# Window attention and row attention on one core: values weighed in four 64x64 tiles, and other orders of the work on each engine

### Which function is being tuned?

```python
def reference(x, ...):                      # x: (4, 64, 64, 64) float32
    x = x + _L0_conv_ref(_gn(x), ...)       # shifted 8x8 windows, 2 heads of 32, relative bias, mask
    x = x + _L1_conv_ref(_gn(x), ...)       # attention along each image row, gates by sigmoid
    return x
...
        qkv = (xw @ W_qkv + b_qkv).reshape(b, nw, p2, 3, nh, HEAD_DIM)
        sim = jnp.einsum('bwphc,bwqhc->hbwpq', q, k) * scale
        sim = sim + rel_pos[:, ri, rj][:, None, None]
        probs = jax.nn.softmax(sim, axis=-1)
        out = jnp.einsum('hbwpq,bwqhc->bwphc', probs, v)
        out = out @ W_out + b_out
...
        scores = jnp.einsum('bhik,bhjk->bhij', f, g)
        attn = jax.nn.sigmoid(scores)
        out = jnp.einsum('bhij,bhjo->bhio', attn, h)
```

### What does the change do?

The values are no longer stored in block diagonal form with zeros, but as they come, with a column of ones beside each head. A weighing that took 128 rows at once with 66 columns becomes two of 64 rows with 33 columns, in four tiles of 64x64, and both halves of a chunk are weighed in one go. The values of chunk i+2 are made before this weighing. On VectorE the normalizations stand at the head of the next turn and the residual behind the maxima; on ScalarE the output of i-1 is moved between the two exponentials. The first product of the gate stage and four statistics of the second group norm change places, and the moments of its second half are taken two turns later.

```diff
-        v_bd = [sb(f"v_bd{u}", [P, 2, WP, HEADS, 2, DS]) for u in range(V_BUFS)]
+        v_tok = [sb(f"v_tok{u}", [P, 2, WP, HEADS, DS]) for u in range(V_BUFS)]
...
-            def weigh_values(i, half):
+            def weigh_values(i):
...
-                for h in range(HEADS):
+                if i < CHUNKS - 1:
+                    pe.wait_ge(ot_moved, i) if i else pe.wait_ge(v1_moved, 2)
+                else:
+                    pe.wait_ge(o_ready, 2 * i)
+                for half in range(2):
+                    pe.wait_ge(exp_done, 2 * i + half + 1)
                     for b in range(2):
-                        for t2 in range(2):
-                            last = pe.matmul(by_window[t2 * Q:(t2 + 1) * Q, :, b, h],
-                                             probs_t[i % 2][:, half, t2 * HEADS + h, b * Q:(b + 1) * Q],
-                                             v_bd[i % V_BUFS][:, b, 2 * half + t2, h], start=True, stop=True)
+                        for h in range(HEADS):
+                            for m in range(2):
+                                for w2 in range(2):
+                                    t2, rows = (m + w2) % 2, slice(w2 * HALF, (w2 + 1) * HALF)
+                                    at = ((b * 2 + half) * HEADS + h) * DS
+                                    last = pe.matmul(o_bank[w2][t2 * Q:(t2 + 1) * Q, at:at + DS],
+                                                     probs_t[i % 2][rows, half, t2 * HEADS + h, b * Q:(b + 1) * Q],
+                                                     v_tok[i % V_BUFS][rows, b, 2 * half + t2, h], start=True, stop=True)
...
                 scores(i + 1)
+                if i:
+                    transpose_scores(i, 0)
+                    transpose_o(i - 1)
                 transpose_scores(i, 1)
                 if i:
-                    transpose_o(i - 1)
-                else:
-                    pe.wait_ge(v1_moved, 4)
+                    values(i + 2)
...
-                weigh_values(i, 0)
-                if i < CHUNKS - 3:
+                weigh_values(i)
+                if i == 0:
                     values(i + 2)
-                if i:
+                else:
...
                     project(i - 1)
-                weigh_values(i, 1)
-                if i == CHUNKS - 3:
-                    values(i + 2)
...
+            project_fg(0)
             scores(i + 1)
+            transpose_o(i - 1)
             transpose_scores(i, 0)
             transpose_scores(i, 1)
-            transpose_o(i - 1)
-            weigh_values(i, 0)
-            pe.wait_ge(params_row, PARAMS_ROW)
-            project_fg(0)
-            pe.wait_ge(ot_moved, i)
-            weigh_values(i, 1)
+            weigh_values(i)
             project(i - 1)
...
-                if i == 2:
+                if i == 4:
                     group_moments(1, 1)
...
                 if i:
+                    if i <= LATE:
+                        move_x(CHUNKS - LATE + i - 1)
+                    move_k(i + 2, 0)
                     exponentials(i, 0)
-                if 0 < i <= LATE:
-                    move_x(CHUNKS - LATE + i - 1)
-                move_k(i + 2, 0)
-                exponentials(i, 1)
+                if i == 0:
+                    move_k(i + 2, 0)
                 if i:
                     move_o(i - 1)
+                exponentials(i, 1)
...
             for i in range(CHUNKS - 1):
                 if i:
+                    normalize_o(i - 1, 0)
                     normalize_o(i - 1, 1)
+                if i in (GN_X, GN_X1):
+                    group_variance(*((0, 1) if i == GN_X else (1, 0)))
                 if 2 <= i < CHUNKS - 2:
                     x1_statistics(i - 2)
-                if i in (GN_X, GN_X1):
-                    group_variance(*((0, 1) if i == GN_X else (1, 0)))
+                if i == CHUNKS - 2:
+                    add_residual(i - 2)
                 add_bias(i + 1, 0)
+                if i == CHUNKS - 2:
+                    find_max(i + 1, 0)
                 add_bias(i + 1, 1)
-                find_max(i + 1, 0)
+                if i < CHUNKS - 2:
+                    find_max(i + 1, 0)
                 find_max(i + 1, 1)
-                normalize_o(i, 0)
-                if i == CHUNKS - 2:
-                    normalize_o(i, 1)
-                if i:
+                if 0 < i < CHUNKS - 3:
...
                     add_residual(i - 1)
...
                 finish(i)
-                if i < 2:
-                    x1_statistics(CHUNKS - 2 + i)
-                if i == 1:
+                if i < 4:
+                    x1_statistics(CHUNKS - 4 + i)
+                if i == 3:
                     group_moments(1, 1)
-                if i == 2:
+                if i == 4:
                     group_variance(1, 1)
```

More of the change, by code:

```diff
@@ L176, in shifted_window_then_row_attention @@
         o0_bank = ps("o0_bank", [P, 512])[:, :]
-        ot_bank = o1_bank
         o_bank = (o0_bank, o1_bank)
@@ L182, in shifted_window_then_row_attention, with ot_bank @@
         gn_bank = ((qk_bank[:, 0], o0_bank), (o0_bank, o0_bank))
+        def ot_bank(i):
+            return o1_bank if i != CHUNKS - 2 else qk_bank[:, 1]
         def fg_bank(i):
@@ L201, in values_bank @@
         def values_bank(i, b):
-            if i == CHUNKS - 1:
-                return qk_bank[:, b, 0:HT]
             return pt_bank[:, b, 0:HT] if i == 0 else o_bank[b][:, 0:HT] if i == 1 else s_bank[:, b, 0:HT]
@@ L213, in shifted_window_then_row_attention @@
         made = sem("made")
-        v_cleared = sem("v_cleared")
         g_cleared = sem("g_cleared")
@@ L346, in _ @@
             for u in range(V_BUFS):
-                pool.memset(v_bd[u][:], 0.0).then_inc(v_cleared, 1)
+                pool.memset(v_tok[u][:].rearrange("p b t h d -> p (b t h) d")[:, :, D:DS], 1.0).then_inc(ones_set, 1)
             for dst, src in b_qkv_in:
@@ L375, in _ @@
             pool.wait_ge(gn_scaled, 1)
-            pool.wait_ge(v_cleared, V_BUFS)
             pool.wait_ge(bias_step, BIAS_STEPS)
[L378 to L382, removed]
             for u in range(UNROLL):
@@ L520, in scores @@
                     if i >= 2:
-                        pe.wait_ge(v_moved, 2 * min(i, CHUNKS - 2))
+                        pe.wait_ge(v_moved, i)
                 pe.nop(nofuse=True)
@@ L537, in values @@
                     pe.wait_ge(xt_moved, ROWS + 4)
-                elif i == CHUNKS - 1:
-                    pe.wait_ge(q_moved, i + 1)
-                    pe.wait_ge(k_moved, HEADS * (i + 1))
                 else:
@@ L558, in transpose_scores @@
                 else:
-                    pe.wait_ge(v_moved, 2)
+                    pe.wait_ge(v_moved, 1)
                 for n in range(2 * HEADS):
@@ L563, in transpose_scores @@
                 last.then_inc(pt_done, 1)
-            def weigh_values(i, half):
+            def weigh_values(i):
                 if i == 0:
-                    pe.wait_ge(ones_set, 2 * V_BUFS)
+                    pe.wait_ge(ones_set, V_BUFS)
                 if i == 1:
-                    pe.wait_ge(v1_moved, 4)
+                    pe.wait_ge(v1_moved, 2)
                 else:
-                    pe.wait_ge(v_moved, 2 * (i if i else 1))
-                pe.wait_ge(exp_done, 2 * i + half + 1)
-                if i:
-                    pe.wait_ge(o_ready, 2 * i - 1)
-                by_window = o_bank[half][:, 0:NW * DS].rearrange("p (w2 b h d) -> p w2 b h d", w2=2, b=2, d=DS)
-                for h in range(HEADS):
-                    for b in range(2):
-                        for t2 in range(2):
-                            last = pe.matmul(by_window[t2 * Q:(t2 + 1) * Q, :, b, h],
-                                             probs_t[i % 2][:, half, t2 * HEADS + h, b * Q:(b + 1) * Q],
-                                             v_bd[i % V_BUFS][:, b, 2 * half + t2, h], start=True, stop=True)
+                    pe.wait_ge(v_moved, max(i, 1))
+                if i < CHUNKS - 1:
[4 more added lines that the diff above has]
+                    pe.wait_ge(exp_done, 2 * i + half + 1)
+                    for b in range(2):
+                        for h in range(HEADS):
[6 more added lines that the diff above has]
+                                                     v_tok[i % V_BUFS][rows, b, 2 * half + t2, h], start=True, stop=True)
                 last.then_inc(pv_done, 1)
@@ L587, in transpose_o @@
                 for b in range(2):
-                    by_window = ot_bank[:, b * HT:(b + 1) * HT].rearrange("p (i t2 w2 j) -> p w2 t2 i j", i=WS, t2=2, w2=2)
+                    by_window = ot_bank(i)[:, b * HT:(b + 1) * HT].rearrange("p (i t2 w2 j) -> p w2 t2 i j", i=WS, t2=2, w2=2)
                     for w2 in range(2):
@@ L629, in _ @@
                     transpose_x(CHUNKS - LATE + i - 1)
-                if i:
-                    transpose_scores(i, 0)
                 if i in (GN_X, GN_X1):
@@ L651, in _ @@
                     project(i - 1)
```

(72 more changed lines are left out.)

### What did one profiled run look like?

The page is one execution under the profiler, slowest core; times in us unless marked ns, Lnnn a source line. Parts: engine busy times, 40 slices in busy tenths (PEclk is TensorE's granted clock), DMA queues, the critical chain, the costliest instruction groups (busy, mean ns, idle before and its releaser), DMA issues.

```text
span 169.8 us, 8333 instructions
## 1 busy us (share of the span) xinstructions
PE 157.1 (93%) x3632; PEld 120.2 (71%) x3632; DVE 134.5 (79%) x306; ACT 113.1 (67%) x195; POOL 90.6 (53%) x171
## 2 busy tenths in 40 slices
PE   4877899999999999999999999999999999999990
PEld 4856686777678677777767776787668687877680
DVE  0457898999999797797779899799899877776751
ACT  2443889798778779779777867865844654646350
POOL 8999825843856964674485478557131653130000
PEclk9999999999999999999999999999999999999999
DMA  6996960000000000000000000000004344434434
GB/s 132 217 178 137 232 152 13 13 13 0 4 4 0 4 4 4 4 0 4 4 6 0 4 4 0 4 4 0 4 19 111 77 106 99 109 84 113 108 89 124
DMA packets 35765, 9.26 MB, mean 55 GB/s; under 512 B 35696, under 2 KB 35696, under 8 KB 35728
## 3 DMA queue, kind: packets, MB, share of 16 engines
q1 hardware_dynamic: 32768, 7.94, 21.6%
q10 hardware_dynamic: 2640, 0.66, 2.0%
q0 software_dynamic: 320, 0.12, 0.4%
HBM read 4.52 MB, written 4.19 MB: 51 GB/s over the span
## 4 chain that ended last, share of the span: by engine, by line
PE 66%; DVE 14%; SPq 5%; POOL 4%; ACT 4%; issue 3%; DMA 2%; POOLq 0%
PE s_bank L528 9%; PE pt_bank L561 8%; PE o_bank L579 8%; PE qk_bank L505 7%; SPq L297 5%; PE pt_bank L726 5%; PE o_bank L668 5%; PE pt_bank L713 4%; PE qk_bank L684 4%; PE s_bank L698 4%; PE s_bank L548 3%; PE pt_bank L606 3%; PE o_bank L590 3%; DVE scores_s L963 2%; DMA x_in<-in_x_dram 2%
## 5 line engine op out<-in xcount | busy, mean ns | idle before, releaser
L438 POOL TENSOR_TENSOR scores_s<-scores_s,row_max 128x512 f32<-128x512 f32 x32 | 32.8, 1045 | 33.9 <-DVE row_max L968 33.9
L963 DVE TENSOR_TENSOR scores_s<-s_bank,score_bias 128x512 f32<-128x512 f32 x32 | 20.7, 686 | 9.5 <-PE s_bank L528 9.3
L866 ACT ACTIVATE g_bd<-o_bank,bias_fg 32x256 f32<-32x256 f32 x30 | 14.0, 467 | 17.5 <-DVE f_bd L1000 17.1
L820 ACT ACTIVATE probs_t<-pt_bank 128x512 f32<-128x512 f32 x32 | 19.0, 596 | 7.9 <-PE pt_bank L561 7.9
L579 PEld LDWEIGHTS o_bank<-v_bd,probs_t 128*64 128x64 f32 x512 | 17.6, 137 | 8.4 <-issue 7.7
L805 ACT ACTIVATE k_bd<-qk_bank,bias_k_bd,head_mask 128x512 f32<-128x512 f32 x30 | 23.4, 784 | 0.0
L431 POOL TENSOR_SCALAR x1n<-image,rstd,shift 128x512 f32<-128x512 f32 x16 | 12.3, 772 | 19.2 <-PE qk_bank L684 19.1
L579 PE MATMUL o_bank<-v_bd,probs_t 128*64 128x66 f32 x512 | 22.1, 228 | 0.2 <-ACT o_t L825 0.2
L561 PE MATMUL pt_bank<-ident,scores_s 128*128 128x128 f32 x128 | 20.5, 285 | 0.6 <-POOL scores_s L438 0.6
L968 DVE TENSOR_REDUCE row_max<-scores_s 128x8 f32<-128x512 f32 x32 | 20.4, 676 | 0.0
L561 PEld LDWEIGHTS pt_bank<-ident,scores_s 128*128 128x128 f32 x128 | 13.6, 141 | 8.1 <-POOL scores_s L438 5.1
(11 more groups left out here) (122 smaller groups left out, 297.1 us busy)
## 6 DMA issues: line engine op xcount, KB each, us to landing
out_dram<-y_out SPq DMA_DIRECT2D x27, 128.0 KB, 2.4
x_in<-in_x_dram SPq DMA_DIRECT2D x24, 128.0 KB, 3.3
x_in<-in_x_dram ACTq DMA_DIRECT2D x4, 128.0 KB, 4.4
x_in<-in_x_dram SPq DMA_DIRECT2D x8, 64.0 KB, 2.6
out_dram<-y_out SPq DMA_DIRECT2D x8, 64.0 KB, 1.7
out_dram<-y_out ACTq DMA_DIRECT2D x1, 128.0 KB, 2.4
rel_run<-in_L_conv_rel_pos_dram POOLq DMA_DIRECT2D x4, 28.2 KB, 5.5
bias_qkv<-in_L_conv_b_qkv_dram POOLq DMA_DIRECT2D x6, 0.2 KB, 2.6
```

The source lines that it names most:

```text
L438: pool.tensor_tensor(p, p, row_max[i % 2][:, half].unsqueeze(2).to_broadcast([P, NW, Q]), ALU.subtract).then_inc(s_shifted, 1)
L820: act.activation(probs_t[i % 2][:, half].rearrange("p t q -> p (t q)"), pt_bank[:, half], ACT.Exp).then_inc(exp_done, 1)
L866: act.activation(g_bd[i % 2][f_rows], rows[g_rows], ACT.Identity, bias=bias_fg[g_rows, :]).then_inc(g_moved, 1)
L963: dve.tensor_tensor(scores_s[i % 2][:, half].rearrange("p (t2 w) k -> p t2 (w k)", t2=2), s_bank[:, half].rearrange("p (t2 x) -> p t2 x", ...
```

### What were the times without the change?

| | |
|---|---|
| time, median of 3 runs | 171.37 us (170.36 to 172.46) |
| the profiled execution | 171.57 us, span 169.8 us |
| busy share of the span | PE 93%, DVE 79%, ACT 67%, POOL 53% |
| one chunk in the steady part (68.54 to 74.50 us in the chain) | 5.96 us |
| weighing of the values (L579), all of it | 22.1 us of PE, 512 records |
| chain that ended last, by engine | PE 66%, DVE 14% |
| granted TensorE clock | 1.0 throughout |

### Faster or slower?

Slower: a run takes 5.6% more time than it did.

The changed kernel takes 180.73 us (median of 4 runs, 179.57 to 181.85) against 170.99 us: a ratio of 1.0561, 95% interval 1.0502 to 1.062. It is slower, as the point forecast had it, but by 9.7 us where 2.5 were forecast, and outside the range.

The account below looks back on a forecast made before the run. TensorE was taken to set the steady pace at 5.96 us a chunk, the change closing a VectorE loop of about 6.15. Loop +2.3, gate wait +1.3 and savings -1.2 made about +2.4: 173.5 us, 8 in 10 within 168 to 178.

Parts of the forecast that it names:

- the point forecast: Whole kernel: 173.5 us predicted for the changed kernel, slower than before.
- the range: Whole kernel: 168 to 178 us, given 8 chances in 10.
- a change within 2%: Whole kernel: time within 2% of the kernel before, chance 0.46; faster by over 2% had 0.19.
- Its own sum: Whole kernel: +2.3 for the loop, +1.3 for the gate stage's wait, -1.2 for two savings, about +2.4 us.
- the 64x64 weighing takes an estimated 0.9 us a chunk instead of 1.23: TensorE, each chunk: 64 records of about 15 ns, between 0.55 and 1.1 us; alone saving about 0.3 us.
- a loop through VectorE of 5.25 us and the weighing: Steady part: residual, normalizations, statistics, bias additions, values, projection, handing over, plus weighing: about 6.15 us a chunk against 5.96.
- over some twelve chunks that adds 2.3 us: Loop over chunks: about 6.15 us a chunk against 5.96, carried over some twelve chunks, adds 2.3 us.
- 1.3 us of wait for the later variance in the gate stage: Gate stage: second group's variance two turns (5.4 us) later turns 4.1 us of slack into about 1.3 us of wait.
- 0.6 us for a statistic: Path at 124 us: one statistics leaves it, saving 0.6 us.
- 0.6 us gained at the start by one move of the values: Start of the kernel: one values move leaves it, saving 0.6 us.
- The rival named as slower: Weighing: smaller tiles cost 64-column price, 1.1 us; 6.35 us a chunk, some 176.5 us; slower by over 2%: 0.35.

### Why the direction was right and the size wrong

The main cause: on VectorE the change puts each chunk's two normalizations behind the residual of the chunk before, the residual waits for the projection, and TensorE now runs the projection behind the whole weighing. So TensorE waits for what comes behind them. With the normalizations put ahead of the residual, and nothing else undone, the changed kernel took 172.29 us, 1.0004 of the kernel before (0.9957 to 1.0051), against 1.0561 for the change. With the projection put ahead of the weighing alone it took 175.9 us (1.0267); with residual and normalization swapped in the kernel before alone, 172.61 us (1.0013). So the loss in the loop over chunks takes both orders together, VectorE's and TensorE's.

Of the 8.1 us by which the span grew, 5.3 arise in the loop over chunks (from the scores of chunk 1 to those of chunk 14, 84.59 us instead of 79.31), and these the main cause explains: with the normalizations first that stretch took 76.35 us, and with the projection ahead of the weighing 79.75. Another 1.8 us arise in the last two chunks, and they stay for the most part with the normalizations first (16.1 us, before 14.66, changed 16.48); the equal total of that kernel is a loop 3.0 us faster than before against some 2.8 us lost elsewhere. The other 1.0 us, at the start and in the gate stage, is of the size by which these parts, with no change in them, differ from one execution to the next (0.4 and 1.0 us, with residual and normalization swapped in the loop before). In what follows a turn is one pass of the loop; a steady one has no step beside those that every chunk needs.

- Said: a slowdown, 173.5 us. The direction came true, but the forecast held a change within 2% likelier (0.46) than a slowdown of more (0.35). Its own sum gives 173.8 (171.37 + 2.4).
- Said: the 64x64 weighing takes an estimated 0.9 us a chunk instead of 1.23. It took 0.91, in part by luck: the estimate carried a trend in columns on, 34 ns for 128 and 22 ns for 64 to 15 ns for 33, from mean busy times, in which records overlap. By that measure the weighing took 17.8 ns (18.2 us for 1024 records). The better reading is a price per record in the chain: 64 records of 33 columns in 0.91 us are 14.2 ns each, and the 32 records of 64 columns of the row attention's product, 0.46 us in the chain before, 14.4 ns. The Trainium skill, TensorEngine Tiling (Array Packing), section Instruction Overhead, says a very short matmul lasts as long as one of some 60 columns. The equal price of 33 and 64 columns agrees. The 128 columns of the scores took 1.03/32 = 32 ns. Each of these records has a weight load of its own, and no run shows which of the two sets the price.
- Said: a loop through VectorE of 5.25 us and the weighing, about 6.15 us a chunk. It was 6.12 us, with the links named: residual 1.00, normalizations 1.14, statistics 0.60, bias additions 1.24, values 0.70, weighing 0.91, projection 0.53. The path was right; that the sum came so close is helped by errors that cancel (values 0.55 in the forecast, projection 0.66).
- **The step that failed: "over some twelve chunks that adds 2.3 us".** It took all turns alike. The six steady turns added 1.0 us together, which fits; the whole loop added 5.3. Four turns have another TensorE step that needs the normalized outputs of the chunk before ahead of the scores, and these outputs had moved behind the residual and, early on, behind up to three statistics. The two turns with a transpose of x waited 1.2 and 2.1 us (the first for the statistics alone, and still so with the normalizations first), the two with group moments 1.4 us each; before, none of these steps waited for normalized outputs. From the scores of chunk 1 to those of 6 the loss is 3.5 us, although the turns behind the second transpose and the moments ran in 5.41 us, and from 12 to 14 it is 0.8 us. The prediction asked which wait closes the loop and not who else waits for what was moved.
- Left out of the sum: the last two chunks up to the first gate scores, 16.48 us instead of 14.66. There the weighing waits 0.5 us for an exponential and an output transpose 0.9 us for its normalization; no run singled them out, and the stretch still takes 16.1 us with the normalizations first. The cause of this part is open.
- Said: 1.3 us of wait for the later variance in the gate stage, less 0.6 us for a statistic. The slack it started from was 3.9 us and not 4.1: the product began at 140.36 us, and the 140.6 is GpSimd's next normalization. The wait was 1.74 us, and the stage took 49.06 us instead of 48.57. With the moments put back this wait went, but in one run the stage wasn't shorter (49.8 us), so its price is open.
- Said: 0.6 us gained at the start by one move of the values. The move did shrink, from 1.23 us to 0.60, but ScalarE's next move then waited 0.28 us for its product and began at 23.97 us instead of 24.01. The scores of chunk 1 began 0.5 us later, those of chunk 0 already 0.34 us later; no gain is seen.
- The rival named as slower, 64x64 records as dear as 64-column ones with 176.5 us, had the price per record right, but put the weighing at 1.1 us, 0.2 us too high, and couldn't have carried 180.7. Nor does its 1.1 us follow from the 22 ns that the forecast read for 64 columns: 64 such records would be 1.4 us, and the half of that 0.7 and not 0.55.
- Not foreseen: the clock. The spans differ by 8.1 us, the medians by 9.7; two of the four runs took 181.8 us at a mean granted clock of 0.985, the others 179.6 at 0.998. Where the clock fell in the longer two isn't shown.

So the smaller tiles saved 3.9 us of weighing, and TensorE was busy 7.8 us less in all, but its waits grew by 15.9 us: 6.0 more for bias additions ahead of the values, 7.5 for normalized outputs, 1.7 for the gate stage's chunk, and small ones.

### What carries over to other kernels?

When an operation moves behind another on one engine, list every reader of its result on the other engines, turn by turn, and not only the reader that closes the steady loop: here two stretches with four such turns lost 4.2 us, six steady turns 1.0. A wait that shows up is not yet the one to cut: with the values moved out of the way of the bias additions (6.2 us of waits) 6.3 us of waits for another engine's move came in their place and the steady turn went from 6.12 us only to 5.98, while with the normalizations first on VectorE it went to 5.78 and the waits for normalized outputs from 7.5 to 2.1 us. On an engine that is no bottleneck (VectorE was busy 79% before), run first what others wait for, and what itself has to wait last.

### What did the runs show of the hardware?

- In 64x64 tiles a float32 record of 33 columns costs about as much as one of 64: 14.2 ns in the weighing (64 records in 0.91 us), 14.4 ns in the row attention's product (32 in 0.46 us) and 16 ns in the values (32 in 0.51 us, with the normalizations first).
- A wait of about 2.1 us was followed by a fall of TensorE's granted clock in one execution and not in another. With the gate stage's moments put back, TensorE waited 2.10 us, from 40.5 to 42.6 us, and the clock stood at 0.50 from 44 to 47 us, the lower level (1.2 GHz of 2.4), with TensorE busy all through, and was back at 1.00 by 48 us; in the profile of the changed kernel the same wait of 2.09 us left it at 1.00. The Trainium skill, TensorE: Matmul & The Clock Gate, section Part 1: The HAM clock gate (the "warmup" mystery), says that the clock has these two levels and that activity lifts the lower one. The trace agrees with 0.50 and 1.00.
- With the values behind the weighing and the projection TensorE stopped twice, for 1.3 and 1.5 us, in the middle of the values' matmuls, waiting for nothing that the profile shows. The changed kernel, with the same number of instructions (9315), has no such stop above 0.2 us on TensorE; with the gate stage's moments put back one of 1.6 us stands at the start, ahead of transposes of x. The cause is open.
